# Join, experts and degrees in one block, GpSimd without borders; gate logits from fp16 halves; the transposed input by its own DMA

### What is the reference?

```python
xn = _layernorm(x)
x = x + L0_gnn(xn, src, dst) + L0_mix(xn)        # edge maximum per target, attention over channels + MLP
y = _layernorm(x)
w = softmax(mean(y[None], axis=0) @ Wr + br)     # the gate: 8 experts, one softmax per node
h = relu(bn(y @ W1 + b1)); h = relu(bn(h @ W2 + b2))
x = x + sum_e((h @ Wo + bo) * w)                 # all 8 experts, 256x256 matrices
xn = _layernorm(x)
x = x + L1_gnn(xn, edge_index) + L1_mix(xn)      # three SAGE convolutions (mean over edges), linear attention
x = x + L1_ffn(_layernorm(x))                    # the upper half of the nodes only
```

### Which lines change?

The stages join, experts and `between` are put in one block. `Part` allocates SBUF as `Scope` does, but leaves its semaphores to a common scope, so that no clearing and no barrier stands between the three; where a stage needs the results of the one ahead of it, its engines now wait on semaphores (`split_low`, `lowed`, `w_copied`, `mixed.added`). GpSimd has one list for all three: in the join one scatter stands before every second gather instead of every one, and after the gathers all remaining scatters follow. The gate's logits are made from fp16 high and low halves (`product3`, three products for each pair) and come one step later in the pipeline. `c.xT` is no longer made by transposes and copies, but is loaded by one DMA from a transposed copy of `x` that is a new input; the two remaining transposes of a group alternate between two pairs of banks. The diff, without the lines whose indentation alone changed:

```diff
...
+class Part(ExitStack):
+
+
+    def __init__(self, nc, scope, stage):
+        super().__init__()
+        self.nc, self.scope, self.stage = nc, scope, stage
+
+    def sb(self, name, shape, dt=F32):
+        return self.enter_context(self.nc.sbuf_tensor(f"{self.stage}_{name}", shape, dt))
+
+    def sem(self, name):
+        return self.scope.sem(f"{self.stage}_{name}")
+
+
 def constants(nc, c):
...
                             sp.dma_start(tiles(dram.rows, g, n)[p], xt[p, 4 * g:4 * g + n]).then_inc(b_stored, 16)
+                    sp.dma_start(c.xT[:, :, 0:N], rows128(xT)).then_inc(w.loaded, 16)
                     sp.wait_ge(no_carry, 1)
...
                     pe.wait_ge(xn_ready, 4 * g + n)
-                    for k, (a, h) in enumerate(((xn, 0), (xn, 1), (xt, 0), (xt, 1))):
-                        if g >= 1:
-                            pe.wait_ge(taken, 4 * (g - 1) + k + 1)
+                    for h in range(KH):
+                        if g >= 2:
+                            pe.wait_ge(taken, KH * (g - 2) + h + 1)
                         for i in range(n):
-                            ins = nc.tensor.transpose(ps[k][:, B * i:B * (i + 1)], a[:, 4 * g + i, half(h)], c.ident[0:B, 0:B])
+                            ins = nc.tensor.transpose(ps[KH * (g % 2) + h][:, B * i:B * (i + 1)], xn[:, 4 * g + i, half(h)], c.ident[0:B, 0:B])
                         ins.then_inc(turned, 1)
 
                 def b_rows(j):
 
-                    pe.wait_ge(taken, 4 * (j // 4) + 4)
+                    pe.wait_ge(taken, KH * (j // 4) + KH)
                     if j >= 3:
...
-    for k, (out, h) in enumerate(((c.yn, 0), (c.yn, 1), (c.xT, 0), (c.xT, 1))):
-        act.wait_ge(turned, 4 * g + k + 1)
-        nc.scalar.copy(out[:, h, 4 * B * g:4 * B * g + n * B], ps[k][:, 0:n * B]).then_inc(taken, 1)
+    for h in range(KH):
+        act.wait_ge(turned, KH * g + h + 1)
+        nc.scalar.copy(c.yn[:, h, 4 * B * g:4 * B * g + n * B], ps[KH * (g % 2) + h][:, 0:n * B]).then_inc(taken, 1)
...
         br = s.sb("br", [B, NEXP])
+        Wrh, Wrl = s.sb("Wrh", [P, KH, NEXP], F16), s.sb("Wrl", [P, KH, NEXP], F16)
+        wr_high, wr_low = s.sem("wr_high"), s.sem("wr_low")
         sd, rs = s.sb("sd", [B, 2, 4]), s.sb("rs", [B, 2, 4])
...
-        @block.gpsimd
-        def _(pool):
+        def gpsimd(pool):
+            placed = EDGED
                 for j in range(NB):
                 if j >= MR:
-                    place_cells(nc, c, dram, pool, EDGED + j - MR, EDGED + j - MR + 1)
+                    if j % 2:
+                        place_cells(nc, c, dram, pool, placed, placed + 1)
+                        placed += 1
                     pool.wait_ge(turned, 2 * ((j - MR) // 4) + 2)
                 nc.gpsimd.indirect_dma_start(m[:, j % MR, :], None, dram.runs[:, :],
                                              bass.IndirectOffsetOnAxis(ap=c.last_idx[:, j:j + 1], axis=0)).then_inc(got[j % MR], 16)
-            place_cells(nc, c, dram, pool, EDGED + NB - MR, JOINED)
+            place_cells(nc, c, dram, pool, placed, L, made)
 
-        @block.scalar
-        def _(act):
+        def scalar(act):
             act.wait_ge(w.loaded, w.total)
+            nc.scalar.activation(Wrh[:], w.Wr[:], ACT.Copy, scale=WS).then_inc(wr_high, 1)
             act.wait_ge(eps_ready, 1)
...
-            @block.vector
-            def _(dve):
+        def vector(dve):
                 v = nc.vector
...
+                dve.wait_ge(wr_high, 1)
+                v.scalar_tensor_tensor(Wrl[:], w.Wr[:], WS, Wrh[:], ALU.mult, ALU.subtract).then_inc(wr_low, 1)
                 dve.wait_ge(bn_sd, 2)
...
                         if g >= 2:
-                        dve.wait_ge(logits, g - 1)
                         dve.wait_ge(lowed, g - 1)
...
             dve.wait_ge(logits, G4)
-            step(v.tensor_tensor(lg[:], ps[5][0:B, 0:NB * NEXP].rearrange("p (j e) -> p j e", e=NEXP),
-                                 br[:].unsqueeze(1).to_broadcast([B, NB, NEXP]), ALU.add))
+            step(v.scalar_tensor_tensor(lg[:], ps[5][0:B, 0:NB * NEXP].rearrange("p (j e) -> p j e", e=NEXP), 1.0 / WS,
+                                        br[:].unsqueeze(1).to_broadcast([B, NB, NEXP]), ALU.mult, ALU.add))
             wide_mx = mx[:].unsqueeze(2).to_broadcast([B, NB, NEXP])
...
+            def gate_logits(g):
+
+                if g == 0:
+                    pe.wait_ge(wr_low, 1)
+                pe.wait_ge(lowed, g + 1)
+                for j in range(4 * g, 4 * g + size(g)):
+                    tok = slice(B * j, B * (j + 1))
+                    ins = product3(nc, ps[5][0:B, NEXP * j:NEXP * (j + 1)], [(c.eh[:, k, tok], c.el[:, k, tok]) for k in range(KH)],
+                                   [(Wrh[:, k, :], Wrl[:, k, :]) for k in range(KH)])
+                ins.then_inc(logits, 1)
+
             pe.wait_ge(hot_ready, 1)
...
                         ins.then_inc(turned, 1)
-                if t >= 3:
-                    g = t - 3
-                    pe.wait_ge(scaled, g + 1)
-                    for i in range(size(g)):
-                        j = 4 * g + i
-                        ins = product(nc, ps[5][0:B, NEXP * j:NEXP * (j + 1)], [y[:, g % 2, k, B * i:B * (i + 1)] for k in range(KH)],
-                                      [w.Wr[:, k, :] for k in range(KH)])
-                    ins.then_inc(logits, 1)
+                if t >= 4:
+                    gate_logits(t - 4)
                 if 1 <= t <= G4:
...
                         spread_carry(j)
+            gate_logits(G4 - 1)
             pe.wait_ge(ready, 2)
...
+        out = Names()
+        out.sync, out.tensor, out.scalar, out.vector = sync, tensor, scalar, vector
+        out.gpsimd, out.split_low, out.pieces, out.lowed, out.groups, out.w_copied = gpsimd, split_low, len(parts), lowed, G4, w_copied
+        return out
+
 
-def experts(nc, c, w, dram, made, beside):
+def experts(nc, c, sc, w, dram, made, join):
 
 
-    with Scope(nc, "experts") as s:
+    with Part(nc, sc, "experts") as s:
         gb = [s.sb(f"gb{e}", [P, T]) for e in range(NEXP)]
...
-        @block.tensor
-        def _(pe):
+        def tensor(pe):
             parts = lambda W, e, h: [(W[0][:, e, k, half(h)], W[1][:, e, k, half(h)]) for k in range(KH)]
...
+            pe.wait_ge(join.split_low, join.pieces)
+            pe.wait_ge(join.lowed, join.groups)
+            for k in range(2):
+                pe.wait_ge(join.w_copied[k], (join.groups + 1 - k) // 2)
             tile(0)
...
+        out = Names()
+        out.sync, out.tensor, out.scalar, out.vector = sync, tensor, scalar, vector
+        out.added, out.added_total = dx, NT + 1
+        return out
+
 
-def between(nc, c, dram, w, z, rows, staged, qT, ctx, loads, beside):
+def between(nc, c, sc, dram, w, z, rows, staged, qT, ctx, loads, mixed):
...
-        @block.tensor
-        def _(pe):
+        def tensor(pe):
             def qkv(j):
...
+            pe.wait_ge(mixed.added, mixed.added_total)
             for t in range(G4 + 3):
...
+            act.wait_ge(mixed.added, mixed.added_total)
             for t in range(G4 + 3):
...
+            dve.wait_ge(mixed.added, mixed.added_total)
             v.memset(c.yh[:, :, N:NP], 0.0)
...
                 (w.nb[:], i.norm_b), (w.b2[:], i.b_fc2), (w.b1[:], i.b_fc1)]
-            w.total = 16 * len(loads[2:])
-            edges(nc, c, i.src, i.dst, i.x, dram, w, loads)
+            w.total = 16 * len(loads[2:]) + 16
+            edges(nc, c, i.src, i.dst, i.x, i.xT, dram, w, loads)
         f16 = c.a[:].bitcast(F16)
         c.yh, c.yl = f16[:, :, 0:NP], f16[:, :, NP:2 * NP]
         f16 = c.yn[:].bitcast(F16)
         c.eh, c.el = f16[:, :, 0:NP], f16[:, :, NP:2 * NP]
-        with Scope(nc, "w1") as g:
+        sc = Scope(nc, "mid")
+        with Part(nc, sc, "w1") as g:
             w = Names()
-            w.loaded, mats = g.sem("w1_loaded"), [g.sem(f"expert{n}_loaded") for n in range(3)]
+            w.loaded, mats = g.sem("loaded"), [g.sem(f"expert{n}_loaded") for n in range(3)]
             w.Wr, w.bo = g.sb("Wr", [P, KH, NEXP]), g.sb("bo", [NEXP, D])
...
             each = range(NEXP)
-            with Scope(nc, "staged") as st:
+            with Part(nc, sc, "staged") as st:
                 f = [st.sb(f"float{n}", [P, NEXP, KH, D]) for n in range(2)]
+                made = g.sem("cells_made")
                 plan = [
                     (w.Wr[:], rows128(i.Wr), w.loaded), (w.bo[:], i.bo, w.loaded), (w.bn[:], i.bn, w.loaded),
                     *((f[n][:, e], blocks(a)[:, e], mats[n]) for n, a in enumerate((i.W1, i.W2)) for e in each)]
                 pieces = lambda f, W, sem: [(f[:, e:e + 2], W[0][:, e:e + 2], W[1][:, e:e + 2], sem, 16 * NEXP) for e in range(0, NEXP, 2)]
-                join_norm_gate(nc, c, dram, w, ([(f[0][:, e], blocks(i.Wo)[:, e], mats[2]) for e in each],
```

(232 more changed lines are left out.)

898 lines of the change are left out of this document (359 added, 539 removed).

### What does the profiler show before the change?

How to read it: one execution, slowest core, us unless ns; L and a number is a source line. 1 busy time by engine, 2 the same in 40 slices (tenths; PEclk the granted TensorE clock), 3 DMA queues, 4 the chain that set the end, 5 groups by cost and what they waited for, 6 DMA issues and landing times. The chain is left out here.

```text
span 2062.5 us, 24094 instructions
## 1 busy us (share of the span) xinstructions
PE 1617.1 (78%) x7942; PEld 957.1 (46%) x7942; DVE 1211.3 (59%) x2794; ACT 546.8 (27%) x907; POOL 1074.6 (52%) x882
## 2 busy tenths in 40 slices
PE   6966656355454497899999988779998999999377
PEld 6862222122122275455555546555556556555255
DVE  6886877667767455677777765734553213344621
ACT  4001011101101023566667655610001002000042
POOL 0787878777877686788777778810000000000065
PEclk9756877778777555999999998989999999999689
DMA  6455787887888621221111111064442454486221
GB/s 176 128 148 150 200 237 216 228 225 216 217 227 213 151 52 22 62 33 37 33 32 37 28 14 30 1 145 110 109 109 55 121 131 132 104 194 157 60 69 30
DMA packets 200471, 239.16 MB, mean 116 GB/s; under 512 B 69342, under 2 KB 177257, under 8 KB 195121
## 3 DMA queue, kind: packets, MB, share of 16 engines
q1 hardware_dynamic: 127809, 177.07, 32.6%
q0 software_dynamic: 71920, 60.43, 13.1%
q10 hardware_dynamic: 654, 0.56, 0.1%
HBM read 150.80 MB, written 86.24 MB: 115 GB/s over the span
## 5 line engine op out<-in xcount | busy, mean ns | idle before, releaser
L286 POOL DMA_INDIRECT edge_ring<-b_rows,all_src_idx x400 | 492.9, 1232 | 177.0 <-issue 174.0
L729 POOL DMA_INDIRECT adjacency<-all_cell_val,all_cell_idx x400 | 489.8, 1225 | 141.8 <-issue 121.3
L1614 PE MATMUL bank<-w_big,w_zh 125*128 125x448 f16 x1050 | 371.7, 354 | 11.2 <-DMA w_big<-adjacency 11.2
L1614 PE MATMUL bank<-w_big,w_zl 125*128 125x448 f16 x1050 | 371.6, 354 | 0.0
L2037 POOL DMA_INDIRECT ffn_rows<-x_rows,ffn_idx x13 | 15.8, 1216 | 617.4 <-DVE ffn_idx L1922 613.8
L546 DVE SCALAR_TENSOR_TENSOR edge_ring<-edge_ring,w_keep 125x256 f32<-125x256 f32 x399 | 193.0, 484 | 117.6 <-DMA edge_ring<-b_rows,all_src_idx 99.7
L1095 ACT ACTIVATE bank<-bank,w_shift,w_scale 128x448 f32<-128x448 f32 x224 | 155.8, 696 | 96.8 <-PE bank L739 81.6
L1614 PEld LDWEIGHTS bank<-w_big,w_zh 125*128 125x128 f16 x1050 | 103.0, 98 | 109.6 <-DMA w_big<-adjacency 11.4
L1614 PEld LDWEIGHTS bank<-w_big,w_zl 125*128 125x128 f16 x1050 | 103.1, 98 | 100.1 <-issue 7.4
L704 DVE SCALAR_TENSOR_TENSOR edge_junk<-bank,all_key_c,all_later 125x400 f16<-125x400 f32 x232 | 145.6, 627 | 0.0
L739 PE MATMUL bank<-all_yn,w_W1h 128*128 (+1 forms) x448 | 123.8, 358 | 8.1 <-DVEq L1129 6.1
(11 more groups left out here) (470 smaller groups left out, 3101.3 us busy)
## 6 DMA issues: line engine op xcount, KB each, us to landing
w_big<-adjacency SPq DMA_DIRECT2D x104, 490.0 KB
run_max<-edge_ring SPq DMA_DIRECT2D x40, 1120.0 KB
adjacency<-edge_zero SPq DMA_DIRECT2D x25, 714.0 KB
experts_gb<-gate_rows SPq DMA_DIRECT2D x56, 224.0 KB
edge_ring<-b_rows,all_src_idx POOLq DMA_INDIRECT x400, 10.2
adjacency<-all_cell_val,all_cell_idx POOLq DMA_INDIRECT x400
w_big<-adjacency SPq DMA_DIRECT2D x104, 56.9 KB
run_max<-edge_ring SPq DMA_DIRECT2D x40, 130.0 KB
```

Of the source, the lines that this page charges most:

```text
L286: nc.gpsimd.indirect_dma_start(ring[:, k % RING, :], None, dram.rows[:, :], bass.IndirectOffsetOnAxis(ap=c.src_idx[:, k:k + 1], axis=0)).t ...
L729: nc.gpsimd.indirect_dma_start(dram.adj_flat, bass.IndirectOffsetOnAxis(ap=c.cell_idx[:, k:k + 1], axis=0), c.cell_val[:, k:k + 1], None). ...
L1614: ins = mm(ps[4 * b + h][:, 0:T], z[:, g * JG + j, half(h)], adj[g][:, j, :], start=(g == 0 and j == 0 and z is zh), stop=False)
```

### How long did it take before?

| | before |
|---|---|
| median of 3 runs | 2065.51 us (2064.28 to 2066.98) |
| the profiled execution's own time | 2064.31 us |
| span of its profile | 2062.5 us |
| TensorE busy | 1617.1 us (78%) |
| VectorE busy | 1211.3 us (59%) |
| GpSimd busy | 1074.6 us (52%) |
| ScalarE busy | 546.8 us (27%) |
| 400 gathers of `b_rows` on GpSimd (L286) | 492.9 us, 1232 ns each |
| 400 scatters of cells on GpSimd (L729) | 489.8 us, 1225 ns each |
| mean granted clock of TensorE | 0.858 |

### What happened to the run time?

Faster: a run takes 0.59% less time than it did.

| | before | after |
|---|---|---|
| median | 2066.24 us (2064.28 to 2070.40, 4 runs) | 2053.20 us (2049.48 to 2054.27, 4 runs) |
| span of the profiled execution | 2062.5 us | 2047.7 us |

The ratio is 0.9941, with a 95% interval of 0.9923 to 0.9959: 12 us faster (8 to 16 us), where 21 us were forecast, and 0.2 us outside the stated range.

The account below looks back on a forecast made before the run. GpSimd's list of indirect DMAs was taken to set the pace up to the first adjacency load, the other engines having some 5 us of slack: -20 + 4 - 5 = -21 us, predicting 2044 us, range 2037 to 2053 us.

Parts of the forecast that it names:

- the term of 20 us for the pauses: GpSimd at the borders to the experts and the next stage: both late pauses fall to 0.3 us, 20.0 us gained.
- the terms for the pauses and the join: GpSimd's list: -20 us for the two late pauses, +4 us for added waiting in the join.
- The start: At the start, half of each group's transposes go, 0.9 of 1.9 us in six groups: first gather some 5 us earlier.
- The input's DMA: Under the gathers: the transposed input's DMA runs beneath gathers that are issue-bound; no cost was entered in the sum.
- The wait in the join: Join: the ninth gather's pause stays, and GpSimd waits more often for TensorE's transposes, 4 us lost.
- three larger pauses: GpSimd behind its first gather: 3.6 us in the join, 15.2 us before the experts, 5.4 us before the next stage.
- The other engines: Up to the first adjacency load: barriers 4 and 5 us, start 5 us, logits 7 us; -21 us, ahead of the last scatter.
- The strongest other outcome: Experts: without the pause, one tile stays at the lower clock, some 50 us added, about 2090 us; slower given 0.03.

### Why was the prediction wrong: the removed pauses had hidden a blocked GpSimd?

The direction and the place were right, the size was not: 21 us were forecast, 12 us (8 to 16 us) measured. The step that failed is the term of 20 us for the pauses of 15.2 and 5.4 us at the two borders: it took their full length for issuing time won, with every issue as short as before, and the 15.2 us from a single profile.

**The main cause.** Where GpSimd no longer stands at the first border, it meets VectorE's densest work, which holds its issues: part of the pause comes back as longer scatters, and the border had been worth less than the pause it showed. In the 135 us behind the first gather of the join GpSimd's issues, 1.2 us each when nothing disturbs them, took 1.9 us over that in all before the change and 8.3 us after it: 6.4 us were given back. 4 us of them are one scatter of 5.20 us that coincides with a gap-free row of VectorE operations, four of which have both operands in SBUF (the low halves of Wo). Before the change that row ran while GpSimd stood at the border. With these four operations reading one operand from PSUM instead, at equal length, the long scatter fell to 1.19 us and all issues together to 4.6 us over their regular length; with each of them done twice, two scatters took 10.7 us together, and the sum was 12.5 us over. The first variant's median was 8.9 us below the second's. In the one profile of the first the last scatter came no earlier than in the changed kernel, counted from the join's first gather (649.1 against 649.5 us); in that of the second it came 5.8 us later. Most of the other 2.4 us stands in three issues of 2.15 to 2.19 us; each begins 0.1 us behind a VectorE operation that makes a low half of W1 or W2, with both operands in SBUF as well, but no run took those away. The Trainium skill, "SBUF — State Buffer", section "Who interferes with whom", says that a VectorE instruction with two inputs in SBUF contends with a GpSimd instruction that reads SBUF. By that rule the trace agrees: the scatter lasted 5.20 us beside such a row and 1.19 us beside one with a single SBUF input.

**The size of a border.** The 15.2 us of one profile were taken as the border's price. With the start alone changed, or the gate alone, the same border showed a pause of 4.9 us, and there GpSimd was through 2.7 and 5.5 us after VectorE's last operation. So a border at which GpSimd comes last costs it about 5 us; the rest of the 15.2 us was GpSimd waiting for the other engines' join, which ended 8.9 us later than with the start alone changed (826.4 against 817.5 us). In these two kernels the long scatter (5.6 and 6.5 us) stood ahead of the border, hidden by nothing, and the issues took 8.8 and 9.6 us over their regular length, as much as after the change. Before the change, then, GpSimd lost this time in one of two ways, by waiting at the border while VectorE's row ran or by being held by the row. The border's pause (over the regular 0.3 us) and the longer issues together are 16.8 us in the profile of before, 13.4 and 14.2 us in the two others, and 8.3 us after: the first border was worth 5 to 9 us and not 15. From the join's first gather to the last scatter it is 663.7 us in before, 661.0 and 660.5 us in those two, and 653.2 us with the common block alone.

The join of the profile of before ran at a granted clock of 0.55 between 720 and 760 us, against 0.76 with the start alone changed and 0.64 with the gate alone; that this made it late is likely, but not shown. The window view of before and of after (start and end, length, busy us of TensorE, its weight loads, VectorE, ScalarE and GpSimd, then granted clock, DMA share, GB/s) shows such a difference too:

```profile
720.00:760.00 40.00, 35.84 (x127) 26.76 (x127) 21.05 (x37) 7.58 (x9) 32.08 (x27) 0.55 0.28 68
```

```profile
720.00:760.00 40.00, 34.48 (x186) 26.02 (x184) 26.08 (x45) 10.26 (x13) 32.38 (x26) 0.77 0.31 73
```

0.55 is close to TensorE's lower level of 1.2 GHz all the time (0.50), 0.77 is about half the time at 2.4 GHz; in the 40 us ahead of it TensorE was busy for 19.4 us in before and for 20.6 us in after, so its own activity there does not tell the two apart. With the common block alone the time fell by 0.28% (0.11 to 0.44%), 6 us, and not by the 16 us that the terms for the pauses and the join made together. That fits the 7 to 8 us between 653.2 and the 661.0 and 660.5 us.

**The start.** Half the transposes gone was to bring 5 us. Groups came at 4.31 us instead of 5.16 us, and the first gather 4.4 us earlier. Over the profiles of several kernels with either start the first gather differs by 3.7 us and that of the join by 3.6 us, and with this part alone the kernel was 0.14% faster (0.28% faster to 0.01% slower), 3 us. The mechanism held, the term was 1 to 2 us too large. The input's DMA of 3,125 KB did run free of charge under the gathers: with it alone added, the first 50 gathers had a mean distance of 1.553 us, against 1.551 us.

**The wait in the join.** The prediction allowed 4 us of added waiting for TensorE's transposes. The pause at the ninth gather grew by 1.3 us (3.61 to 4.88 us), later ones stayed at 0.3 us in the profile: 3 us too cautious, which hid part of the main miss. In two of the five profiles with the common block the join's last gather waited 1.8 us as well. The prediction counted three larger pauses of GpSimd behind its first gather; there is a fourth, 6.5 us at the border into the join, which the change leaves as it was (6.6 us), so the sum is not touched.

**The other engines.** They were to finish 21 us earlier, still ahead of the last scatter. They finished 23.4 us earlier and now have 12 us of slack instead of 5. That slack is shown by leaving out the last 16 scatters: the list is then 23 us shorter, but the adjacency load moved by only 13 us, to the moment of the other engines' result. The gate's fp16 halves therefore bring nothing by themselves: alone they changed the time by 0.06% (0.19% faster to 0.07% slower).

**The sum for the two profiles.** First gather -4.4 us, up to the join's first gather +2.4, pauses from there on -18.8 (23.7 to 4.9 us over the regular 0.3 us), longer issues +4.6 (+6.4 in the join, -1.8 in later stages), last scatter to first load 0, last load and `sage` to the end +1.3: -14.9 us, against 14.8 us between the spans. Alone the three parts (common block, start, gate) were 0.28, 0.14 and 0.06% faster, together 0.48%; the whole was 0.59% (0.41 to 0.77%), so they add up within the intervals. For the pauses and the waiting in the join the forecast was -16 us: this pair of profiles has -14.2 us (-18.8 and +4.6), but its 15.2 us pause is not what the two other kernels with that border show, and by the medians the common block alone brought 6 us. For the start, forecast at -5 us, it is -2.0 us in the pair and 3 us by the medians. So most of the miss lies in the term for the pauses.

**The strongest other outcome**, a tile of the experts at the lower clock, did not come: the granted clock was 1.00 in every stretch read between 840 and 1200 us, as before.

**What stays open.** The kernel before took from 2060.4 to 2070.4 us over all its runs. Profiles of kernels with the same `sage` and last stage have from 701.8 to 705.4 us behind the first matmul of `sage`, and those with the same start differ by 2.7 us at the first gather. No run here tells why, nor what sets the granted clock in the join, which differed between profiles of the same join. Nor was it tried how a further profile of before divides its border into waiting and blocked scatters.

### What carries over to other kernels?

When one engine's list of instructions sets the end, a pause in it is not worth its length: ask what the neighbours did during the pause, and whether they will stand in the way of the instructions that move there. On this chip a GpSimd that issues indirect DMAs should be looked at together with VectorE: where VectorE has a row of operations with both operands in SBUF, keep one operand in PSUM if it can be, break the row, or let it run where GpSimd waits anyway. And a pause read in a single profile is one draw of it; the border that showed 15.2 us showed 4.9 us in two kernels that had not touched it.

### What did the runs show of the hardware?

- Beside a row of VectorE operations of which four or more have both operands in SBUF, one indirect DMA issue of GpSimd was held for 3.8 to 5.7 us (it took 5.0 to 6.9 us instead of 1.2), longer than any single VectorE operation of the row (1.2 us) and also through the 0.66 us copies from PSUM between them. The Trainium skill, "SBUF — State Buffer", section "SBUF: two separate sides", speaks of a lock held for the whole instruction; here a row without gaps acted nearly like one long instruction, though in the row of doubled length one scatter did end in the middle, after 5.69 us.
- The same operation, with one operand in PSUM and of the same 1.20 us, did not hold GpSimd at all (issues of 1.19 us beside it).
- At a border between two blocks, with its semaphores cleared, GpSimd stood idle for 4.9 us where it came last. The other borders show 5.3 to 6.7 us and once 15.2 us, and there waiting can be in it: at the second border of the kernel before, VectorE's last operation ended at 1232.1 us, 2.3 us before GpSimd's next scatter.
